# Probes, loads, splits and order of work in a two-role GRU and feed-forward block on eight cores

**Profiler page.** How to read it: one execution, slowest core, us unless ns; L and a number is a source line. 1 busy time by engine, 2 the same in 40 slices (tenths; PEclk the granted TensorE clock), 3 DMA queues, 4 the chain that set the end, 5 groups by cost and what they waited for, 6 DMA issues and landing times.

```text
span 81.3 us, 1755 instructions; the slowest of 8 cores (77.7 to 81.3 us)
## 1 busy us (share of the span) xinstructions
PE 72.0 (89%) x457; PEld 46.8 (58%) x457; DVE 57.0 (70%) x152; ACT 46.8 (58%) x96; POOL 24.5 (30%) x37
## 2 busy tenths in 40 slices
PE   4999889999980999999999999299999999999940
PEld 1353524464620574354445888197899897898820
DVE  0067857999589807406999999999797988934120
ACT  3303849984300199999997752403433499495920
POOL 5015539143000001200488434603913543220000
PEclk9999999999999579999999999965999999999998
DMA  0878899610100059920000000000000000000111
GB/s 0 246 135 219 267 380 318 222 66 4 16 4 0 8 189 260 370 93 0 0 4 8 0 0 0 0 0 8 0 0 0 0 0 4 0 8 4 65 65 65
DMA packets 3326, 6.15 MB, mean 76 GB/s; under 512 B 368, under 2 KB 1008, under 8 KB 3312
## 3 DMA queue, kind: packets, MB, share of 16 engines
q1 hardware_dynamic: 3168, 5.85, 23.4%
q10 hardware_dynamic: 144, 0.13, 0.5%
HBM read 5.59 MB, written 0.39 MB: 74 GB/s over the span
## 4 chain that ended last, share of the span: by engine, by line
PE 81%; issue 6%; DVE 4%; ACT 3%; POOL 2%; DVEq 0%; ACTq 0%; POOLq 0%
PE bank L1103 11%; PE bank L1104 11%; PE bank L1107 10%; PE bank L1190 9%; PE bank L1345 7%; PE bank L1112 7%; PE bank L1194 4%; PE bank L1242 3%; PE bank L1284 2%; PE bank L1249 2%; PE bank L1317 2%; POOL s_lo L385 2%; PE bank L1318 2%; PE bank L1324 2%; DVE wh_raw L802 1%
## 5 line engine op out<-in xcount | busy, mean ns | idle before, releaser
L374 POOL TENSOR_TENSOR rstd<-var_eps,minus_half 128x2 f32<-128x2 f32 x10 | 8.0, 801 | 13.1 <-DVE var_eps L748 13.1
L1104 PE MATMUL bank<-xin_hi,wh_lo 128*128 128x512 f16 (+1 forms) x32 | 10.4, 326 | 0.0
L1107 PE MATMUL bank<-xin_lo,wh_hi 128*128 128x512 f16 (+1 forms) x32 | 10.4, 326 | 0.0
L1103 PE MATMUL bank<-xin_hi,wh_hi 128*128 128x512 f16 (+1 forms) x32 | 10.4, 326 | 0.0
L380 POOL TENSOR_TENSOR xin_lo<-hs,xin_hi 128x256 f16<-128x256 f32 x4 | 3.4, 872 | 20.1 <-ACT xin_hi L509 20.1
L1112 PE MATMUL bank<-const-bfloat16-1.0 128*128 128x512 bf16 x17 | 6.6, 536 | 1.1 <-PEq L116 1.1
L385 POOL TENSOR_TENSOR s_lo<-wh_raw,s_hi 128x512 f16<-128x512 f32 x4 | 5.5, 1371 | 4.6 <-ACT s_hi L535 4.6
L522 ACT ACTIVATE z<-bank,lead_sb 128x512 f32<-128x512 f32 (+1 forms) x8 | 4.6, 577 | 3.6 <-PE bank L1107 3.5
L1103 PE MATMUL bank<-xm_hi,w_hi 128*128 128x256 f16 (+1 forms) x12 | 4.3, 361 | 2.5 <-issue 2.4
L794 DVE TENSOR_TENSOR_SCAN hs<-a,bb 128x512 f32<-128x512 f32 x4 | 5.8, 1450 | 0.0
L782 DVE SCALAR_TENSOR_TENSOR bb<-bank,bh,z 128x512 f32<-128x512 f32 (+1 forms) x8 | 4.8, 600 | 1.0 <-PE bank L1107 0.8
(11 more groups left out here) (138 smaller groups left out, 193.5 us busy)
## 6 DMA issues: line engine op xcount, KB each, us to landing
wz_raw<-wz SPq DMA_DIRECT2D x4, 256.0 KB, 5.9
wh_raw<-wh SPq DMA_DIRECT2D x2, 512.0 KB, 9.6
up_raw<-up SPq DMA_DIRECT2D x3, 256.0 KB, 4.8
dn_raw<-dn SPq DMA_DIRECT2D x3, 256.0 KB, 5.0
w_raw<-w SPq DMA_DIRECT2D x2, 256.0 KB, 5.6
mid_sb<-mid SPq DMA_DIRECT2D x1, 384.0 KB, 7.0
lead_sb<-lead SPq DMA_DIRECT2D x1, 274.0 KB, 3.4
lead_sb<-own SPq DMA_DIRECT2D x1, 256.0 KB, 5.4
```

What stands on the lines that cost most here:

```text
L374: nc.gpsimd.tensor_tensor(rstd[n][:, at], var_eps[n][:, at], minus_half[:, 0:len(tiles)], ALU.pow).then_inc(s_rstd[n], 1)
L1103: nc.tensor.matmul(psum, w_hi[n][:, block, w_cols], v_hi, start=first, stop=False)
L1104: nc.tensor.matmul(psum, w_lo[n][:, block, w_cols], v_hi, start=False, stop=False)
L1107: return nc.tensor.matmul(psum, w_hi[n][:, block, w_cols], v_lo, start=False, stop=final)
```

**Old kernel.**

| | before |
|---|---|
| median time of 3 executions, us | 82.18 (82.16 to 82.81) |
| the profiled execution's own time, us | 82.81 |
| span of its slowest core (core 4), us | 81.3 |
| spans of the even cores 0, 2, 4, 6, us | 80.0, 79.9, 81.3, 80.8 |
| their mean granted TensorE clock | 0.975, 0.997, 0.955, 0.979 |
| spans of the odd cores 1, 3, 5, 7, us | 78.1, 78.8, 78.5, 77.7 |
| core 4, busy us: PE, PEld, DVE, ACT, POOL | 72.0, 46.8, 57.0, 46.8, 24.5 |
| core 4, chain that ended last: PE, issue, DVE, ACT, POOL | 81%, 6%, 4%, 3%, 2% |

**Task.**

```python
# x: (4, 1024, 128); six modulation rows sa, ca, ga, sb, cb, gb of silu(c) @ wmod
h = _layernorm(x, axis=-1) * (1 + ca) + sa
# attention stand-in: a minimal GRU over the tokens, 512 wide
x_in = silu(h @ W1 + b1)
x_skip = silu(h @ W2 + b2)
z = sigmoid(x_in @ Wz + bz)
h_tilde = x_in @ Wh + bh
hs = scan(a=1 - z, b=z * h_tilde)          # hs[t] = a[t] * hs[t-1] + b[t]
x = x + ga * ((x_skip + hs) @ Wo + bo)
h = _layernorm(x, axis=-1) * (1 + cb) + sb
# the feed-forward part: layernorm, attn_w with residual, an expert for each 256 tokens, next_w
x_attn = layernorm(h, ln_g, ln_b) @ attn_w + attn_b + h
y = gelu(x_attn @ w1[e] + b1[e]) @ w2[e] + b2[e]
x = x + gb * gelu(y @ next_w + next_b)
```

**Change tried.** ScalarE's arms get a table probe for Silu, as their first instruction on even cores, and the Sigmoid and Gelu probes stand at other places. The transfer of wo is issued ahead of SyncE's fork, and the arms' waits before the expert weights are gone. On even cores plane 3 of the first group and all planes of the second get their s_lo on VectorE, on odd cores all planes of the first group. The splits of up1 and up0 stand elsewhere, and so do some transposes, expansions and output products of TensorE. On odd cores nine filler products are added around the second norm. Below is the diff with the even cores' arms and the odd cores' fillers; the odd cores' other reorderings are left out. The probe itself, `load_table`, is one activation of a 128x1 tile.

```diff
@@ -324,16 +324,14 @@
                 sp.dma_start(out_d[:, r.cols(p)], result[:, r.cols(p)]).then_inc(s_stored, 16)
 
             def early():
-                sp.wait_ge(s_skip_psum, 1)
-                for n in ("wo", "up0", "dn0", "up1", "dn1", "up2", "dn2"):
+                for n in ("up0", "up1", "up2", "dn0", "dn1", "dn2"):
                     load_weight(n)
                 store(EARLY, 0)
                 store(EARLY, 1)
                 sp.wait_ge(s_stored, 32)
 
             def late():
-                sp.wait_ge(s_xin_psum, J + 1)
-                for n in ("wo", "up2", "dn2"):
+                for n in ("up2", "dn2"):
                     load_weight(n)
                 store(LATE, 0)
                 sp.wait_ge(s_stored, 16)
...
@@ -352,6 +350,7 @@
             for k in range(2):
                 load_piece("wh", k)
             sp.dma_start(bo_rows, rows_d.broadcast_to([P, D])).then_inc(s_rows_in, 16)
+            load_weight("wo")
             odd = sp.partition_id() % 2
             with sp.If(odd == 1):
                 late()
...
@@ -398,14 +397,9 @@
                 mixed_low(r, 0, 0)
                 mixed_low(r, 0, 1)
                 mixed_low(r, 0, 2)
-                mixed_low(r, 0, 3)
-                mixed_low(r, 1, 0)
                 rsqrt(2, 0, r.parts[0])
                 rsqrt(2, 1, r.parts[1])
-                mixed_low(r, 1, 1)
                 rsqrt(3, 0, r.parts[0])
-                mixed_low(r, 1, 2)
-                mixed_low(r, 1, 3)
                 rsqrt(3, 1, r.parts[1])
                 rsqrt(2, 2, r.parts[2])
                 rsqrt(3, 2, r.parts[2])
...
@@ -416,10 +410,6 @@
                 own_low(1, N)
                 own_low(2, N)
                 own_low(3, N)
-                mixed_low(r, 0, 2)
-                mixed_low(r, 0, 3)
-                mixed_low(r, 0, 0)
-                mixed_low(r, 0, 1)
                 rsqrt(2, 0, r.parts[0])
                 rsqrt(2, 1, r.parts[1])
                 rsqrt(3, 0, r.parts[0])
...
@@ -576,13 +566,14 @@
 
             def early():
                 r = EARLY
+                load_table(ACT.Silu)
+                split_hi("up1")
+                block_skip_plane(0)
                 own_plane(0, SLOT)
-                block_skip_plane(0)
                 own_plane(1, SLOT)
                 block_skip_plane(1)
                 own_plane(2, SLOT)
                 block_skip_plane(2)
-                own_high(0, SLOT)
                 block_skip_plane(3)
                 own_plane(3, SLOT)
                 front_skip_plane(0)
...
@@ -591,40 +582,40 @@
                 front_skip_plane(3)
                 gate_plane(r, 0, 0)
                 output_weight_high()
+                load_table(ACT.Sigmoid)
+                own_high(0, SLOT)
+                gate_plane(r, 0, 1)
                 own_high(1, SLOT)
-                gate_plane(r, 0, 1)
+                gate_plane(r, 0, 2)
                 split_hi("up0")
                 own_high(2, SLOT)
-                load_table(ACT.Sigmoid)
                 own_high(3, SLOT)
-                gate_plane(r, 0, 2)
-                mixed_high(r, 0, 0)
                 split_hi("up2")
                 gate_plane(r, 0, 3)
+                mixed_high(r, 0, 0)
                 mixed_high(r, 0, 1)
                 gate_plane(r, 1, 0)
-                split_hi("up1")
                 mixed_high(r, 0, 2)
                 mixed_high(r, 0, 3)
                 gate_plane(r, 1, 1)
+                mixed_high(r, 1, 0)
                 mixed_high(r, 1, 1)
-                mixed_high(r, 1, 0)
                 gate_plane(r, 1, 2)
                 gate_plane(r, 1, 3)
                 turned2(r, 0)
+                load_table(ACT.Gelu)
                 turned2(r, 1)
                 mixed_high(r, 1, 2)
+                attended_high(r, 0)
                 mixed_high(r, 1, 3)
-                attended_high(r, 0)
-                load_table(ACT.Gelu)
+                folded_weight(r)
                 expanded(r, 0, 0)
                 expanded(r, 0, 1)
+                attended_high(r, 1)
                 expanded(r, 0, 2)
-                attended_high(r, 1)
-                folded_weight(r)
                 expanded(r, 0, 3)
+                turned2(r, 2)
                 expanded(r, 1, 0)
-                turned2(r, 2)
                 contracted(0)
                 expanded(r, 1, 1)
                 expanded(r, 1, 2)
...
@@ -802,6 +794,12 @@
                 nc.vector.scalar_tensor_tensor(out=sum_plane(r, u, j), in0=hs[:, j, tokens], scalar=UNSCALE,
                                                in1=skip[:, j, at], op0=ALU.mult, op1=ALU.add).then_inc(s_sum, 1)
 
+            def mixed_low(r, u, j):
+                dve.wait_ge(s_s_hi[j], u + 1)
+                at = sum_cols(r, u)
+                nc.vector.tensor_tensor(s_lo[:, j, at], sum_plane(r, u, j), s_hi[:, j, at], ALU.subtract
+                                        ).then_inc(s_s_lo[u][j], 1)
+
             def centred_attention():
                 dve.wait_ge(s_wa_mean, 1)
                 nc.vector.tensor_tensor(raw["wa"][:, 0], raw["wa"][:, 0], bank[3][:, 0:D], ALU.subtract).then_inc(s_wa_ready, 1)
...
@@ -915,6 +913,7 @@
                 r = EARLY
                 gated_weight()
                 residual_rows(r)
+                split_lo("up1")
                 centred_attention()
                 driven(r, 0, 0)
                 split_lo("wo", wo_gated)
...
@@ -923,6 +922,7 @@
                 summed(r, 0, 0)
                 scanned(r, 0, 1)
                 driven(r, 0, 2)
+                split_lo("up0")
                 summed(r, 0, 1)
                 scanned(r, 0, 2)
                 driven(r, 0, 3)
...
@@ -930,11 +930,11 @@
                 scanned(r, 0, 3)
                 driven(r, 1, 0)
                 summed(r, 0, 3)
-                split_lo("up1")
                 scanned(r, 1, 0)
-                split_lo("up0")
+                summed(r, 1, 0)
+                mixed_low(r, 0, 3)
                 driven(r, 1, 1)
-                summed(r, 1, 0)
+                mixed_low(r, 1, 0)
                 scanned(r, 1, 1)
                 residual1(r, 0)
                 summed(r, 1, 1)
...
@@ -950,35 +950,38 @@
                 modulated2(r, 0)
                 driven(r, 1, 2)
                 stats3(r, 0)
+                modulated2(r, 1)
+                moments3(r, 0)
                 scanned(r, 1, 2)
-                moments3(r, 0)
-                modulated2(r, 1)
                 variance3(r, 0)
+                next_bias_column(r)
+                stats3(r, 1)
                 driven(r, 1, 3)
-                next_bias_column(r)
+                summed(r, 1, 2)
+                attended(r, 0)
                 scanned(r, 1, 3)
-                summed(r, 1, 2)
+                moments3(r, 1)
                 summed(r, 1, 3)
-                attended(r, 0)
-                stats3(r, 1)
-                moments3(r, 1)
                 variance3(r, 1)
+                mixed_low(r, 1, 1)
+                mixed_low(r, 1, 2)
+                mixed_low(r, 1, 3)
                 attended_low(r, 0)
+                attended(r, 1)
                 residual1(r, 2)
-                attended(r, 1)
                 stats2(r, 2)
                 moments2(r, 2)
                 variance2(r, 2)
+                attended_low(r, 1)
                 centred2(r, 2)
-                attended_low(r, 1)
                 modulated2(r, 2)
                 stats3(r, 2)
                 moments3(r, 2)
                 variance3(r, 2)
+                attended(r, 2)
                 split_lo("up2")
-                attended(r, 2)
+                residual2(r, 0)
                 attended_low(r, 2)
-                residual2(r, 0)
                 residual2(r, 1)
                 residual2(r, 2)
 
...
@@ -1399,8 +1406,8 @@
                 block_skip_plane(1)
                 block_skip_plane(2)
                 own_plane(2, SLOT)
+                own_plane(3, SLOT)
                 block_skip_plane(3)
-                own_plane(3, SLOT)
                 front_skip_plane(0)
                 front_skip_plane(1)
                 front_skip_plane(2)
...
@@ -1412,6 +1419,7 @@
                 hidden_front(3, 2 * J)
                 gate_plane(r, 1, 0)
                 hidden_plane(r, 1, 0)
+                output_high(r, 1, 0, 0)
                 gate_plane(r, 1, 1)
                 hidden_plane(r, 1, 1)
                 output_high(r, 0, 0, 0)
...
@@ -1419,11 +1427,10 @@
                 output_high(r, 0, 0, 1)
                 output_low(r, 0, 0, 1)
                 output_high(r, 0, 0, 2)
+                output_low(r, 1, 0, 0)
                 output_low(r, 0, 0, 2)
                 output_high(r, 0, 0, 3)
                 output_low(r, 0, 0, 3)
-                output_high(r, 1, 0, 0)
-                output_low(r, 1, 0, 0)
                 output_high(r, 1, 0, 1)
                 output_low(r, 1, 0, 1)
                 output_high(r, 1, 0, 2)
...
```

(102 more changed lines are left out.)

**Outcome.** Run time went up by 2.0%.

The changed kernel takes 84.03 us (median of 5 executions, 83.25 to 84.64) against 82.27 us (median of 5, 82.16 to 82.81). The ratio is 1.0199, 95% interval 1.0134 to 1.0263: slower, by 2.0% as the best estimate. The profiled execution took 84.03 us, and the span of its slowest core, core 0, is 82.5 us.

The account below looks back on a forecast made before the run. The even cores were taken to set the time, with TensorE nearly full except for a hole before the first output projection. 82.18 - 0.55 - 0.3 - 0.4 = 80.9 us, taken as 81.1 us because VectorE is full behind the hole; range 80.0 to 82.8 us.

Parts of the forecast that it names:

- the early weight transfers ... act off this path: Weight transfers issued early, together with the odd cores' fillers: claimed to act off the even cores' path, with no term in the sum.
- The probe: ScalarE's arm: a 1.28 us table load moves into idle time; 0.25 us off VectorE's start, perhaps 0.3 us more through wo_lo.
- The hole ahead of the output projection: TensorE's idle stretch before the first block's output projection, behind scan, sum, s_hi, s_lo: claimed about 0.55 us shorter net.
- VectorE's longer queue behind the hole: Second block's four s_lo, at most 0.68 us each, ahead of norms, attention, residual: 82.9 us if 1.3 us reaches TensorE; slower 0.18.
- the 0.3 us hoped for from the reordered transposes and expansions: TensorE on the even cores: reordered transposes and expansions fill small waits, 0.3 us off by estimate.
- The clock drop behind the hole: Core 4's granted clock of 0.63 for 4.6 us, 1.7 us lost; a shorter hole avoids it sometimes, a quarter counted, 0.4 us.
- The odd cores' part off the path: The odd cores' fillers were claimed to act off the path, as the even cores set the time; no term in the sum.

**Why the prediction was wrong.**

It forecast 81.1 us (80.0 to 82.8) with a chance of 0.54 for faster; the time is 84.03 us, slower by 2.0%, outside the range.

- **The step that failed: "the early weight transfers ... act off this path".** The transfers have no reader on the path. But each engine takes its own even or odd arm at an If, its fork, and TensorE's first matmul of the even arm came later when the transfers were in flight. Without their wait they kept the DMA engines full (share 1.04, 396 GB/s from 20 to 22 us on the slowest core, against 0.03 on the same core before), and that matmul came at 27.41 us on the mean in place of 26.60 us, 27.81 us on the slowest core. This is the main cause of the outcome. Holding back only three of the seven transfers in the changed kernel (dn0 to dn2, 256 KB each) until behind the fork gave 82.23 us against 83.83 us on the same chip: 1.60 us by the medians, 1.46 us by the means of the executions that the ratios compare, and more than the whole slowdown there (83.83 us against 82.95 us for the kernel before). The issue of the transfers alone, put into the kernel before, lengthened the even cores' mean span from 80.1 to 81.1 us. The way it acts is inferred: 16 KB packets on an instruction queue started at 21.85 us on the mean before and at 22.77 us in the changed kernel, and the arm followed 4.4 to 5.0 us behind the first of them in every profile, so the transfers seem to hold up the fetch of the arm's instructions. The sum had no term for the fork at all, though the profile before showed 1.8 to 2.6 us of "issue" at it, with the transfers silent at that time.
- **A second part of the same step is the clock.** It is granted by half right behind the fork, for longer on some cores than on others. On core 0 of the changed kernel it was 0.51 on the mean from 28 to 34 us, and the arm took 13.0 us to the first scan, against 11.8 to 12.1 us on the other three cores. In each of the five executions of the changed kernel the slowest core is one of the six (of 20 even cores) with a mean granted clock of 0.952 to 0.959: their spans are 82.4 us on the mean, against 80.9 us at 0.972 to 0.979 and 78.5 us at 1.00. With dn0 to dn2 held, five of six executions (81.90 to 82.53 us; the sixth took 88.03 us) have none of their 20 even cores below 0.97. So the time, that of the slowest core, takes the worst fetch and the worst clock, which would explain how 0.8 us on the mean became 1.8 us; no run separates the two.
- **The probe, 0.25 us and perhaps 0.3 us more: the mechanism fits, the size isn't shown.** The probe is a tiny activation that loads ScalarE's table ahead of need. VectorE no longer waits for z, a gate that ScalarE makes; the load of 1.28 us stands at 22.6 us in idle time. With dn0 to dn2 held, the core with no clock drop took 10.48 us from the arm's first matmul to the first scan, against 12.05 us on the core of the kernel before that had none; with a drop it was 11.8 to 12.05 us against 12.05 to 12.4 us. The order of the arm changed too, and no run takes the probe out alone.
- **The hole ahead of the output projection, 0.55 us shorter: mis-sized.** All of the 0.55 us was the probe's; between the first scan and the last s_lo the forecast set 0.68 us off, for the s_lo's move, against 0.68 us on, for the split of up0. That stretch became 0.82 us longer. The last s_lo of the first group (the low half of a sum, for which TensorE waits) went from GpSimd to VectorE and took 0.69 us for 1.34 us on core 0, as forecast; but it stands behind a scan and a sum there, and only 0.40 us came off between its sum and its end. The split of up0, a weight, was priced at 0.68 us and took 1.08 us. The third scan took 2.17 us in place of 1.21 us while GpSimd worked, the second 1.21 us in place of 1.69 us.
- **VectorE's longer queue behind the hole, named as the way to the other side, and the 0.3 us hoped for from the reordered transposes and expansions, come to little together.** From the first scan to the last operation the changed kernel takes 39.05 us, against 38.82 us where the clock held: on core 0 the 0.82 us above, less 0.60 us that the new order gave back behind it. The four s_lo of the second group took 0.42 us each on VectorE, not up to 0.68 us. No run separates the two terms.
- **The clock drop behind the hole, a quarter of 1.7 us: about the right size.** It stood on one of four even cores before, the slowest, and cost 0.87 us there, not 1.7 us; the next core's span was 0.5 us shorter. In the changed kernel's profile it is on none, though the hole was still there. That didn't help, as the clock was lower for longer at the fork.
- **The odd cores' part off the path: right.** Their spans fell by 1.4 to 2.4 us and the time doesn't show it. The nine fillers had no run of their own against the changed kernel on the same chip.

The rest of the change, with the dn transfers held, has the sign that was forecast: 0.9912 of the kernel before (0.9871 to 0.9954), 0.7 us, where 1.1 us had been forecast for the whole.

The Trainium skill, page "Runtime: NRT & Kernel Launch", section "Instruction fetch mechanics", says that instructions are fetched in blocks of 16 KiB and that a taken branch out of the window makes the sequencer wait for a DMA fetch. The traces agree: the first 16 KB packet on an instruction queue starts 4.4 to 5.0 us ahead of the arm's first matmul in all 32 timelines of even cores. The Trainium skill, page "DMA: Bandwidth & Descriptors", section "Queues, rings and completion order", says that a DMA engine takes turns between its queues packet by packet. By that rule a fetch would wait for packets ahead of it. The packet starts 0.9 us later on the mean (21.85 to 22.77 us), and no run here shows where that delay arises.

**What to carry to other kernels.**

A wait ahead of a bulk transfer may guard no data but quiet DMA engines. Before it is taken away, look for a branch in the stretch that the transfer moves into: idle time put down to "issue" behind a fork may be a fetch. Try first to issue early only what ends before the fetch begins; here 1.0 MB of early weights (82.23 us) took no longer than 0.5 MB (82.21 us), and 1.8 MB took about 1.5 us more. And where the time is the slowest of several like cores, look at every one: of the changed kernel's two profiles core 6 was spared in the first and core 4 in the second, and the mean hides such a delay.

**What the runs showed of the hardware that had not been expected.**

- The start of work behind a fork varies with the DMA load: the arm's first matmul spread over 0.5 us across the even cores of the kernel before (26.43 to 26.95 us), and over 2.0 us in the changed kernel (26.56 to 28.52 us in one execution).
- From the arm's first matmul to the first scan the changed arm, with its table load in idle time, took 10.48 us at a whole clock, against 12.05 us before: 1.57 us. With a stretch at half clock there was next to nothing between them (12.05 us before, core 0, and 12.05 us after, core 2). How much of the 1.57 us is the table load's isn't shown.
- Two float32 subtractions of GpSimd back to back and a scan of VectorE, when they ran at the same time, were both longer: 3.60 us for the two and 2.17 us for the scan, against 1.22 us for one and 1.21 us in other places of the same timelines.
